# Mixture-of-experts feed-forward: the next shared block's weights moved into the last routed tiles, weight splits in pieces, four gather buffers

## The chip, the cores and the metric

The kernel runs on one core of one Trainium2 chip. A core has TensorE (PE in the rows; its weight loads are PEld), VectorE (DVE), ScalarE (ACT), GpSimd (POOL) and SyncE (SP), which run at the same time and meet at semaphores. SP, ACT and POOL also issue transfers (DMA). The metric is the device time of one execution in microseconds (us).

## The reference

Two layers; each adds to the stream `x` (16 sequences of 100 tokens, 512 wide) a cross-attention over a context of 361 rows and a mixture-of-experts feed-forward. The change touches the feed-forward alone:

```python
probs = softmax(x @ router);  top_w, top_i = top_k(probs, 2);  top_w /= sum(top_w)
routed = sum over the 2 chosen of 8 experts: top_w * (silu(x @ gate_e) * (x @ up_e)) @ down_e      # 512 -> 352 -> 512
shared = silu(x @ sw_gate) * (x @ sw_up) @ sw_down      # 1408 wide in layer 0; 704 wide, with biases, in layer 1
x = x + tanh(g_ffn) * (routed + shared * sigmoid(x @ shared_gate))    # the sigmoid in layer 0 only
```

## The kernel before

**Precision.** Every f32 operand is split into an f16 high part (ScalarE, a scaled copy) and an f16 low part (VectorE: scaled value minus the high part). `product` (line 1616) does three matmul passes for each product. So weights that arrive by DMA have to be split by ScalarE, then by VectorE, before TensorE can use them.

**Feed-forward of one layer.** The 1600 tokens are 13 tiles of 128 (`TT`), or four chunks of 400 (`CW`). The shared network is cut into blocks of up to 384 hidden columns: four blocks in layer 0 (`NBLK[0]`), two in layer 1. A block has *units*, one for each chunk and 128 hidden columns: 12 units, or 8 in block 1 of layer 0, which is 256 wide. For a unit TensorE does 24 matmuls of 400 columns (gate, then up), ScalarE does SiLU (line 873) and the high part of h (866), VectorE multiplies (1446; 1442 in layer 1) and takes the low part of h (1429). After its units a block is *combined*: for each of 13 token tiles TensorE does the down product (1850; nine matmuls, six in block 1) into one of four PSUM banks and VectorE adds it to `x` (1467), which frees the bank. In the last block of layer 0 the next layer's normalisation and transposes (`add_and_norm`) are woven into the combination.

**Routed tiles.** Block 0 runs first, with the routing tables made beside it. Then come 20 routed tiles (`NTILE`) of 256 slots, each with one expert's weights. For tile i TensorE does 72 matmuls gate and up (three groups m = 0, 1, 2 of hidden columns), transposes the rows of tile i+1 (1869) and does the down product (1894, 18 matmuls, which for q = 0 needs h's low part of m = 0, 1, 2 in turn). VectorE makes h (1505) and its low part (1497), ScalarE SiLU (907) and high part (901). Beside that both split the three pieces of the next expert's weights (gate, up, down: ScalarE 889, VectorE 1484): piece 2 of tile i at the start of tile i, piece 0 of tile i+1 after m = 0, piece 1 of tile i+1 at the very end, after the split of the gathered rows (894, 1490). Weights land in two staging areas in turn, `wproj` and `wst` (in `work`). ScalarE stores the results to `ys_d`.

**After the tiles.** Line 857 and line 1419 split block 1 in one instruction each, of 4608 or 4352 columns, when the last tile is done; the split of block k+1 stands between the units and the combination of block k. SP loads each block into `wst` when the block before it is split. The routed results come back by gathers (POOL, line 603: two indirect DMAs for a token tile) into two buffers `rows[0]`, `rows[1]`; VectorE adds them to `x` (1403, two instructions for a token tile) in the units of the *last* block, one tile a unit from unit 2 on and two a unit from unit 9 on, and only then is the buffer gathered into again. In layer 1 the bias of the down product is added to all of `x` by one instruction (1520) ahead of the combination of block 0.

All order is written out by hand in each engine's program. An engine's instructions run in the order written.

## Time and profile before

| | us |
|---|---|
| median of 3 runs | 2102.76 (2101.98 to 2106.15) |
| the profiled execution | 2103.53 |
| its span in the profile | 2101.5 |
| TensorE busy | 1920.3 (91% of the span) |
| VectorE busy | 1218.4 (58%) |
| ScalarE busy | 832.5 (40%) |
| GpSimd busy | 449.5 (21%) |

TensorE is busy most of the span, so what matters is where it is idle, and where its granted clock falls. The page gives a mean granted clock of 0.971 of full speed.

### The profile page before, as it was taken

How to read it: one execution, taken by the hardware profiler on the slowest of the kernel's cores; microseconds unless marked ns; L12 is line 12 of the kernel's file. 1: busy time of each engine (PE TensorE's matmuls, PEld its weight loads, DVE VectorE, ACT ScalarE, POOL GpSimd, SP SyncE). 2: the span in 40 equal slices, each digit the busy share in tenths (PEclk: the TensorE clock that was granted, in tenths of full speed). 3: DMA queues.
4: the chain of work that ended last, by engine and by line, in shares of the span. 5: the costliest groups of instructions: out<-in, count | busy, mean ns of one | idle time of the engine just before them, and what ended most of it. 6: DMA issues, size and time to landing. Idle time of an engine off the chain costs nothing.

```text
span 2101.5 us, 41682 instructions
## 1 busy us (share of the span) xinstructions
PE 1920.3 (91%) x16171; PEld 1344.7 (64%) x16171; DVE 1218.4 (58%) x2201; ACT 832.5 (40%) x1597; POOL 449.5 (21%) x492
## 2 busy tenths in 40 slices
PE   2989999999999999789978899999999989999987
PEld 1456666664657777545434688888885547777743
DVE  5645555555556666432565477766766566666644
ACT  3422122113336666422223455555553315666620
POOL 0011111103121111100154333333312222111033
PEclk9999999998999999899989999999999999999999
DMA  5010101102236667330030011000002116666534
GB/s 178 1 43 30 43 30 33 41 2 96 101 99 244 249 249 245 134 111 14 21 114 5 29 39 34 28 28 28 28 0 83 58 74 241 246 238 240 178 105 131
DMA packets 52965, 204.60 MB, mean 97 GB/s; under 512 B 10700, under 2 KB 15564, under 8 KB 46712
## 3 DMA queue, kind: packets, MB, share of 16 engines
q1 hardware_dynamic: 28104, 146.31, 19.3%
q0 software_dynamic: 10560, 34.61, 5.8%
q10 hardware_dynamic: 14192, 22.11, 2.8%
q8 instruction: 83, 1.36, 0.3%
q14 instruction: 26, 0.21, 0.0%
HBM read 171.95 MB, written 31.06 MB: 97 GB/s over the span
## 4 chain that ended last, share of the span: by engine, by line
PE 74%; DVE 9%; ACT 9%; issue 4%; DMA 2%; ACTq 1%; POOL 1%; DVEq 0%; POOLq 0%; SPq 0%
PE psum L1616 48%; PE psum L1969 5%; PE psum L1850 5%; PE psum L1954 5%; PE psum L1960 3%; DVE work L1484 3%; ACT work L889 2%; PE psum L1739 2%; ACT big L894 2%; PE psum L1724 2%; DMA big<-ys_d,offset 2%; DVE work L1419 1%; PE psum L1750 1%; ACTq L761 1%; ACT work L979 1%
## 5 line engine op out<-in xcount | busy, mean ns | idle before, releaser
L1616 PE MATMUL psum<-big,work 128*128 128x256 f16 (+1 forms) x2880 | 321.2, 273 | 27.4 <-DVE work L1484 24.1
L1616 PEld LDWEIGHTS psum<-big,work 128*128 128x128 f16 (+1 forms) x2880 | 289.9, 106 | 67.6 <-issue 42.6
L1616 PE MATMUL psum<-nT_hi,work 128*128 128x400 f16 (+1 forms) x1088 | 213.3, 338 | 20.9 <-DVE work L1419 20.0
L979 ACT ACTIVATE work<-psum,cols 100x361 f32<-100x361 f32 x256 | 143.6, 564 | 109.5 <-DVE cols L1582 108.2
L1850 PE MATMUL psum<-work,big 128*128 128x512 f16 (+3 forms) x663 | 155.9, 395 | 32.4 <-DVE x L1467 21.1
L1969 PEld LDWEIGHTS psum<-work 128*100 128x100 f32 (+1 forms) x1536 | 166.5, 168 | 14.2 <-DVE work L1574 5.0
L1582 DVE TENSOR_REDUCE cols<-psum 100x1 f32<-100x361 f32 x256 | 134.1, 528 | 70.3 <-PE psum L1954 63.4
L1616 PEld LDWEIGHTS psum<-nT_hi,work 128*128 128x128 f16 (+1 forms) x1088 | 110.2, 102 | 99.7 <-DVE work L1419 21.0
L1616 PE MATMUL psum<-work,wproj 128*128 128x361 f16 x960 | 159.4, 322 | 11.8 <-issue 5.3
L1969 PE MATMUL psum<-work 128*100 128x32 f32 (+1 forms) x1536 | 166.8, 245 | 1.1 <-DVE work L1574 0.2
L1616 PE MATMUL psum<-wproj,work 128*128 128x512 f16 (+3 forms) x1152 | 163.5, 302 | 2.9 <-DVE work L1558 2.9
L1894 PE MATMUL psum<-work,big 128*128 128x512 f16 (+1 forms) x720 | 162.5, 379 | 1.2 <-DVE big L1497 1.2
L1954 PE MATMUL psum<-work 128*100 128x361 f16 x768 | 161.0, 326 | 0.7 <-ACT work L970 0.6
L1850 PEld LDWEIGHTS psum<-work,big 128*128 128x128 f16 (+3 forms) x663 | 66.6, 102 | 116.9 <-issue 29.6
L1616 PEld LDWEIGHTS psum<-work,wproj 128*128 128x128 f16 x960 | 92.9, 99 | 69.5 <-issue 7.1
L1616 PEld LDWEIGHTS psum<-wproj,work 128*128 128x128 f16 (+1 forms) x1152 | 96.2, 109 | 63.0 <-DVE work L1558 3.4
L1484 DVE SCALAR_TENSOR_TENSOR work<-wproj,work 128x1408 f16<-128x1408 f32 (+1 forms) x60 | 100.0, 1670 | 61.2 <-ACT work L889 61.2
L1574 DVE COPY work<-psum 128x300 f32<-128x300 f32 x256 | 118.8, 464 | 26.6 <-PE psum L1960 18.6
L1484 DVE SCALAR_TENSOR_TENSOR work<-work 128x1408 f16<-128x1408 f32 (+1 forms) x60 | 100.1, 1669 | 57.7 <-ACT work L889 57.4
L1960 PE MATMUL psum<-ident,work 100*128 100x100 f32 x768 | 117.3, 262 | 8.5 <-ACT work L979 7.1
L636 POOL TENSOR_TENSOR work<-work 128x1444 f16<-128x1444 f32 x16 | 46.8, 2928 | 363.8 <-ACT work L800 363.8
L1894 PEld LDWEIGHTS psum<-work,big 128*128 128x128 f16 (+1 forms) x720 | 68.1, 97 | 80.1 <-DVE big L1497 20.4
(187 smaller groups left out, 3030.3 us busy)
## 6 DMA issues: line engine op xcount, KB each, us to landing
wproj<-in_w_expert SPq DMA_DIRECT2D x20, 2176.0 KB, 8.5
work<-in_w_expert SPq DMA_DIRECT2D x20, 2176.0 KB, 8.5
work<-in_ctxT SPq DMA_DIRECT2D x32, 722.0 KB, 4.1
ys_d<-big ACTq DMA_DIRECT2D x40, 512.0 KB, 2.9
xn_d<-norm SPq DMA_DIRECT2D x26, 256.0 KB, 2.0
big<-in_w_attn SPq DMA_DIRECT2D x6, 1024.0 KB, 12.8
work<-in_w_shared SPq DMA_DIRECT2D x2, 2176.0 KB, 8.5
x<-in_x SPq DMA_DIRECT2D x2, 1536.0 KB, 9.1
```

Of the source, the lines that this page charges most:

```text
L636: nc.gpsimd.tensor_tensor(ctx_p[b % 2][1], ctx_f, ctx_p[b % 2][0], ALU.subtract).then_inc(ctx_split, 1)
L889: nc.scalar.activation(wsp[par][0][:, p0:p1], wstage[staged][:, p0:p1], ACT.Copy, scale=WS).then_inc(gw_hi, 1)
L979: nc.scalar.activation(pr[h % NS][0:S, 0:SK], psum[0:S, pl.bank(f"s{h}"), 0:SK], ACT.Exp, bias=nmax[0:S, h % NS:h % NS + 1], accum_out=den ...
L1484: nc.vector.scalar_tensor_tensor(out=wsp[par][1][:, p0:p1], in0=wstage[staged][:, p0:p1], scalar=WS, in1=wsp[par][0][:, p0:p1], op0=ALU.mu ...
L1574: nc.vector.tensor_copy(pT[h % 2], psum[:, pl.bank(f"pT{h}"), 0:3 * S].rearrange("p (t s) -> p t s", t=3)).then_inc(pT_ready, 1)
L1582: nc.vector.reduce_max(nmax[0:S, h % NS:h % NS + 1], psum[0:S, h % NS, 0:SK], AX_X, negate=True).then_inc(nmax_ready, 1)
L1616: ins = nc.tensor.matmul(dst, stationary(sh, k), moving(mh, k), start=n == 0, stop=n == total - 1)
L1850: ins = nc.tensor.matmul(psum[0:tn, 4 + t % 4, :], hT[sh][0:mn, m, t * P:t * P + tn], wsp[par][mh][0:mn, 2 * bn + m * D:2 * bn + (m + 1) * D],
L1894: ins = nc.tensor.matmul(psum[:, 4 + q, :], hg[sh][0:mn, m, q * P:(q + 1) * P], w[mh][0:mn, 2 * GN + m * D:2 * GN + (m + 1) * D], start=n ...
L1954: ins = nc.tensor.matmul(psum[0:S, h % NS, 0:SK], q1[par][sh][:, h, :], k1[par][mh][:, h // 4, :], start=n == 0, stop=n == 2)
L1960: ins = nc.tensor.transpose(psum[:, pl.bank(f"pT{h}"), t * S:(t + 1) * S], pr[h % NS][0:S, t * P:(t + 1) * P], ident[0:S, 0:S])
L1969: ins = nc.tensor.matmul(psum[0:S, 4, h * HD:(h + 1) * HD], pT[h % 2][0:tn, t, :], v1[par][0:tn, t, (h // 4) * HD:(h // 4 + 1) * HD], star ...
```

## The change

1. **Block 1's weights come early.** `staged(1)` is `wproj`, so SP loads block 1 when the last-but-one tile's weights are split. Block 2 follows into `wst` when the last tile's are split.
2. **Splits in pieces.** Every shared block is split in three pieces (gate, up, down), each with its own count in `w_hi` and `w_split`. Block 1's pieces stand in the last tile, one after each group m. TensorE waits for gate and up singly at unit 0, and for the down piece before the combination.
3. **In every tile** the piece 1 of the next expert moves from the end to behind m = 1, on ScalarE and VectorE.
4. **Four gather buffers**: `rows` and `y`, with four landing semaphores; POOL's loop is written out.
5. **Additions spread** (`ADDS`): in layer 0 the routed results are added in block 2's twelve units, and the 13th in block 3's unit 0. In layer 1 ten are added in block 1's units 2 to 11 and three behind the first three additions of its combination. Because `stage1[0]` lies on `y`, SP waits for all 13 additions ahead of the next attention's weights.
6. **Layer 1's bias** is added a token tile at a time, behind block 0's additions.

```diff
@@ -91,6 +91,10 @@
+ADDS = ([(2, t) for t in range(TT - 1)] + [(3, 0)],
+        [(1, t + 2) for t in range(TT - 3)] + [(1, None)] * 3)
@@ -306,6 +310,18 @@
+        def split_before(layer, k):
+            return 3 * (k - 1 + (NBLK[0] - 1) * layer)
+        def staged(k):
+            return wstage[0] if k == 1 else wst
+        def block_part(layer, k, i):
+            n = KC * BWIDTH[layer]
+            return i * n, (i + 1) * n if i < 2 else 2 * n + len(BT[layer][k]) * D
@@ -496,18 +513,18 @@
-                src = a[f"w_shared{layer}"]
+                src, dst = a[f"w_shared{layer}"], staged(k)
...
-                    sp.dma_start(wst[:, 0:WN], src[k]).then_inc(w_loaded, 16)
+                    sp.dma_start(dst[:, 0:WN], src[k]).then_inc(w_loaded, 16)
...
-                    sp.dma_start(columns(wst[:, 0:2 * BN], BW)[:, :, to:to + n],
+                    sp.dma_start(columns(dst[:, 0:2 * BN], BW)[:, :, to:to + n],
...
-                    sp.dma_start(wst[pt:pt + n, 2 * BN + mt * D:2 * BN + (mt + 1) * D],
+                    sp.dma_start(dst[pt:pt + n, 2 * BN + mt * D:2 * BN + (mt + 1) * D],
@@ -535,22 +552,27 @@
-                sp.wait_ge(gw_split, NTILE * len(PIECE) * (layer + 1))
+                sp.wait_ge(gw_split, (NTILE * (layer + 1) - 1) * len(PIECE))
...
+                if layer == 0:
+                    sp.wait_ge(gw_split, NTILE * len(PIECE))
+                    sp.wait_ge(w_loaded, LOADED[0][1])
...
-                    sp.wait_ge(w_split, k + first - 1 - layer)
+                    if k > 2:
+                        sp.wait_ge(w_split, split_before(layer, k))
...
-                    sp.wait_ge(w_split, 2)
+                    sp.wait_ge(w_split, split_before(0, 3))
+                    sp.wait_ge(y_used, TT)
...
-                    sp.wait_ge(w_split, NBLK[0] - 1)
+                    sp.wait_ge(w_split, split_before(0, NBLK[0]))
@@ -595,18 +617,18 @@
-                def fetch(numbers, par, src, count):
+                def fetch(numbers, par, src, count, into, landed):
...
-                        nc.gpsimd.indirect_dma_start(rows[par][:, n, :], None, src, bass.IndirectOffsetOnAxis(offset[:, par, n:n + 1], 0)).then_inc(gathered[par], 16)
+                        nc.gpsimd.indirect_dma_start(into[:, n, :], None, src, bass.IndirectOffsetOnAxis(offset[:, par, n:n + 1], 0)).then_inc(landed, 16)
...
-                    fetch(source[:, bass.ds(i * HALVES, HALVES)], par, xn_d, i + (1 + rounds))
+                    fetch(source[:, bass.ds(i * HALVES, HALVES)], par, xn_d, i + (1 + rounds), rows[par], gathered[par])
@@ -618,17 +640,13 @@
-                def gather_y(t, j, par, reuse=True):
-                    if reuse:
-                        pool.wait_ge(y_used, t + (TT * layer - 1))
-                    fetch(slot_u[:, bass.ds(t, 1), :].rearrange("p o n -> p (o n)"), par, ys_d, t + (1 + rounds + NTILE))
-                gather_y(0, 0, 0, False)
-                gather_y(1, 0, 1, False)
-                with pool.Fori(1, PAIRS) as j:
-                    gather_y(j * 2, j, 0)
-                    gather_y(j * 2 + 1, j, 1)
-                gather_y(TT - 1, PAIRS, 0)
+                def gather_y(t):
+                    if t >= 4:
+                        pool.wait_ge(y_used, t - 3 + TT * layer)
+                    fetch(slot_u[:, t, :], t % 4, ys_d, t + (1 + rounds + NTILE), (rows + y)[t % 4], y_gathered[t % 4])
+                for t in range(TT):
+                    gather_y(t)
@@ -850,11 +868,12 @@
-                def split_hi(k, par, reuse=None):
+                def split_hi(k, par, i, reuse=None):
+                    p0, p1 = block_part(layer, k, i)
...
-                    nc.scalar.activation(wsp[par][0][:, 0:WL[layer]], wst[:, 0:WL[layer]], ACT.Copy, scale=WS).then_inc(w_hi, 1)
+                    nc.scalar.activation(wsp[par][0][:, p0:p1], staged(k)[:, p0:p1], ACT.Copy, scale=WS).then_inc(w_hi, 1)
@@ -910,10 +929,13 @@
+                        if following and m == 1:
+                            piece_hi(par, 1 - par, 1)
+                        if not following:
+                            split_hi(1, 1, m)
...
-                        piece_hi(par, 1 - par, 1)
@@ -938,10 +960,10 @@
-                split_hi(1, 1)
...
-                    split_hi(k + 1, (k + 1) % 2, k - 1)
+                    for i in range(3):
+                        split_hi(k + 1, (k + 1) % 2, i, k - 1)
@@ -1396,11 +1418,10 @@
-                    par = t % 2
-                    done = NTILE // 2 * (layer + 1) + t // 2 + 1 + (PAIRS + 1 - par) * layer
-                    dve.wait_ge(gathered[par], 32 * done)
+                    plan["blk", layer, ADDS[layer][t][0] - 1].free_after(dve, f"d{t}")
+                    dve.wait_ge(y_gathered[t % 4], 32 * (t // 4 + 1 + (TT + 3 - t % 4) // 4 * layer))
...
-                        link(nc.vector.scalar_tensor_tensor(out=x[:, t, :], in0=rows[par][:, c, :], scalar=rt[:, 2 + c, t:t + 1],
+                        link(nc.vector.scalar_tensor_tensor(out=x[:, t, :], in0=(rows + y)[t % 4][:, c, :], scalar=rt[:, 2 + c, t:t + 1],
@@ -1414,9 +1435,10 @@
-                def split_low(k, par):
-                    dve.wait_ge(w_hi, k + first - layer)
-                    nc.vector.scalar_tensor_tensor(out=wsp[par][1][:, 0:WL[layer]], in0=wst[:, 0:WL[layer]], scalar=WS, in1=wsp[par][0][:, 0:WL[layer]],
+                def split_low(k, par, i):
+                    p0, p1 = block_part(layer, k, i)
+                    dve.wait_ge(w_hi, split_before(layer, k) + i + 1)
+                    nc.vector.scalar_tensor_tensor(out=wsp[par][1][:, p0:p1], in0=staged(k)[:, p0:p1], scalar=WS, in1=wsp[par][0][:, p0:p1],
@@ -1449,9 +1471,8 @@
-                        if k == last and u >= 2:
-                            for t in (u - 2,) if u < 9 else (2 * u - 11, 2 * u - 10):
+                        for t in range(TT):
+                            if ADDS[layer][t] == (k, u):
@@ -1468,11 +1489,21 @@
+                    def bias(t):
+                        pl.free_after(dve, f"d{t}")
+                        link(nc.vector.scalar_tensor_tensor(out=x[:, t, :], in0=bias_d[:], scalar=gate[:, 3:4], in1=x[:, t, :], op0=ALU.mult, op1=ALU.add))
...
+                        if layer and k == 0 and t:
+                            bias(t - 1)
+                        if ADDS[layer][min(t + TT - 3, TT - 1)] == (k, None) and t < 3:
+                            add_experts(t + TT - 3)
+                    if layer and k == 0:
+                        bias(TT - 1)
@@ -1505,20 +1536,18 @@
-                        if following and m == 0:
-                            piece_low(i + 1, par, 1 - par, 0)
+                        if following and m < 2:
+                            piece_low(i + 1, par, 1 - par, m)
+                        if not following:
+                            split_low(1, 1, m)
...
-                        piece_low(i + 1, par, 1 - par, 1)
...
-                if layer:
-                    link(nc.vector.scalar_tensor_tensor(out=x[:], in0=bias_d[:].unsqueeze(1).to_broadcast([P, TT, D]), scalar=gate[:, 3:4],
-                                                        in1=x[:], op0=ALU.mult, op1=ALU.add))
@@ -1528,10 +1557,10 @@
-                split_low(1, 1)
...
-                    split_low(k + 1, (k + 1) % 2)
+                    for i in range(3):
+                        split_low(k + 1, (k + 1) % 2, i)
@@ -1810,8 +1839,11 @@
-                        if k == 0 and u == 0:
-                            pe.wait_ge(first_split, 3 * layer + n + 1)
+                        if u == 0:
+                            if k:
+                                pe.wait_ge(w_split, split_before(layer, k) + n + 1)
+                            else:
+                                pe.wait_ge(first_split, 3 * layer + n + 1)
@@ -1835,6 +1865,8 @@
+                    else:
+                        pe.wait_ge(w_split, split_before(layer, k) + 3)
```

Three places in the order. First VectorE in a tile of layer 0 that another follows (tile 18), before:

```order
L1505 TENSOR_TENSOR big<-psum,big 128x256 [waits gh_split,gsil_ready]
L1484 SCALAR_TENSOR_TENSOR work<-work 128x1408 [waits gw_hi]
L1505 TENSOR_TENSOR big<-psum,big 128x256 [waits gh_split,gsil_ready]
L1497 TENSOR_TENSOR big<-big 128x256 [waits gh_hi]
L1505 TENSOR_TENSOR big<-psum,big 96x256 [waits gh_split,gsil_ready]
L1497 TENSOR_TENSOR big<-big 128x256 [waits gh_hi]
L1497 TENSOR_TENSOR big<-big 96x256 [waits gh_hi]
L1490 TENSOR_TENSOR big<-psum,big 128x4x128 [waits xg_hi] x2
L1484 SCALAR_TENSOR_TENSOR work<-work 128x1408 [waits gw_hi]
```

and with the change (lines 1515, 1536, 1528, 1521 are the old 1484, 1505, 1497, 1490):

```order
L1536 TENSOR_TENSOR big<-psum,big 128x256 [waits gh_split,gsil_ready]
L1515 SCALAR_TENSOR_TENSOR work<-work 128x1408 [waits gw_hi]
L1536 TENSOR_TENSOR big<-psum,big 128x256 [waits gh_split,gsil_ready]
L1528 TENSOR_TENSOR big<-big 128x256 [waits gh_hi]
L1515 SCALAR_TENSOR_TENSOR work<-work 128x1408 [waits gw_hi]
L1536 TENSOR_TENSOR big<-psum,big 96x256 [waits gh_split,gsil_ready]
L1528 TENSOR_TENSOR big<-big 128x256 [waits gh_hi]
L1528 TENSOR_TENSOR big<-big 96x256 [waits gh_hi]
L1521 TENSOR_TENSOR big<-psum,big 128x4x128 [waits xg_hi] x2
```

The second 1408-column split stood last, behind the rows' split; it now stands ahead of the third product and of two low parts of h.

Next VectorE in the last tile of layer 0, before (1419 is the whole split of block 1, the row after it would be block 1's first unit):

```order
L1484 SCALAR_TENSOR_TENSOR work<-work 128x1536 [waits gw_hi]
L1505 TENSOR_TENSOR big<-psum,big 128x256 [waits gh_split,gsil_ready] x2
L1497 TENSOR_TENSOR big<-big 128x256 [waits gh_hi]
L1505 TENSOR_TENSOR big<-psum,big 96x256 [waits gh_split,gsil_ready]
L1497 TENSOR_TENSOR big<-big 128x256 [waits gh_hi]
L1497 TENSOR_TENSOR big<-big 96x256 [waits gh_hi]
L1419 SCALAR_TENSOR_TENSOR work<-work 128x4608 [waits w_hi]
```

and with the change (1441 is the split of a piece, 1468 block 1's first unit):

```order
L1515 SCALAR_TENSOR_TENSOR work<-work 128x1536 [waits gw_hi]
L1536 TENSOR_TENSOR big<-psum,big 128x256 [waits gh_split,gsil_ready]
L1441 SCALAR_TENSOR_TENSOR work<-wproj,work 128x1536 [waits w_hi]
L1536 TENSOR_TENSOR big<-psum,big 128x256 [waits gh_split,gsil_ready]
L1528 TENSOR_TENSOR big<-big 128x256 [waits gh_hi]
L1441 SCALAR_TENSOR_TENSOR work<-wproj,work 128x1536 [waits w_hi]
L1536 TENSOR_TENSOR big<-psum,big 96x256 [waits gh_split,gsil_ready]
L1528 TENSOR_TENSOR big<-big 128x256 [waits gh_hi]
L1441 SCALAR_TENSOR_TENSOR work<-wproj,work 128x1024 [waits w_hi]
L1528 TENSOR_TENSOR big<-big 96x256 [waits gh_hi]
```

The one split of 4608 columns behind the tile is now three inside it, the last of 1024 columns, and each has products and low parts of h queued behind it.

Last, SP's queue behind the routed tiles of layer 0, before:

```order
L506 DMA work<-in_w_shared 128x8x256 [waits gw_split]
L510 DMA work<-in_w_shared 128x512 x2
L506 DMA work<-in_w_shared 128x8x320 [waits w_split]
L506 DMA work<-in_w_shared 128x8x64
L510 DMA work<-in_w_shared 128x512 x2
L510 DMA work<-in_w_shared 64x512 x2
L506 DMA work<-in_w_shared 128x8x352 [waits w_split]
L506 DMA work<-in_w_shared 128x8x32
L510 DMA work<-in_w_shared 128x512 x2
L510 DMA work<-in_w_shared 96x512
L510 DMA work<-in_w_shared 32x512
L549 DMA big<-in_w_attn 128x2048 [waits w_split,y_stored1,y_stored0]
```

and with the change (523 and 527 are the old 506 and 510, 571 the old 549):

```order
L523 DMA wproj<-in_w_shared 128x8x256 [waits gw_split]
L527 DMA wproj<-in_w_shared 128x512 x2
L523 DMA work<-in_w_shared 128x8x320 [waits w_loaded,gw_split]
L523 DMA work<-in_w_shared 128x8x64
L527 DMA work<-in_w_shared 128x512 x2
L527 DMA work<-in_w_shared 64x512 x2
L523 DMA work<-in_w_shared 128x8x352 [waits w_split]
L523 DMA work<-in_w_shared 128x8x32
L527 DMA work<-in_w_shared 128x512 x2
L527 DMA work<-in_w_shared 96x512
L527 DMA work<-in_w_shared 32x512
L571 DMA big<-in_w_attn 128x2048 [waits w_split,y_used,y_stored1,y_stored0]
```

Block 1 goes to `wproj` and block 2 no longer waits for a shared block's split (`w_split`) but for the last tile's (`gw_split`); the attention weights also wait for `y_used`.

## Rows read from the trace of the kernel before

**Rows 1.** Stretches: bounds, length, busy (count) of PE, PEld, DVE, ACT, POOL, clock, DMA.

```profile
610.95:865.46 254.51, 243.07 (x1863) 187.26 (x1863) 160.43 (x209) 155.41 (x247) 46.65 (x70) 1.00 0.65 232
...
1734.15:1989.93 255.78, 243.08 (x1862) 185.60 (x1863) 161.38 (x209) 155.42 (x247) 43.61 (x70) 1.00 0.66 231
...
888.40:923.65 35.25, 35.25 (x192) 19.67 (x193) 6.92 (x13) 7.01 (x15) 3.09 (x5) 0.92 0.30 90
```

**Rows 2.** Timeline of tile 17: start, us, engine, line, operation [idle before <- releaser].

```profile
838.42 8.03 PE L1616 MATMUL psum<-big,work 128*128 128x256 f16 x72 [0.58 <-DVE work L1484]
839.14 1.48 ACT L889 ACTIVATE work<-work 128x1536 f16<-128x1536 f32 x1 [0.66 <-ACT big L922]
840.65 1.76 DVE L1484 SCALAR_TENSOR_TENSOR work<-work 128x1536 f16<-128x1536 f32 x1 [2.36 <-ACT work L889]
...
843.87 0.38 ACT L907 ACTIVATE big<-psum 128x256 f32<-128x256 f32 x1 [0.97 <-PE psum L1616]
...
846.90 0.42 DVE L1505 TENSOR_TENSOR big<-psum,big 96x256 f32<-96x256 f32 x1 [1.68 <-ACT big L907]
...
847.16 4.05 PE L1894 MATMUL psum<-work,big 128*128 128x512 f16 x18
...
850.04 1.63 DVE L1484 SCALAR_TENSOR_TENSOR work<-wproj,work 128x1408 f16<-128x1408 f32 x1 [0.46 <-ACT work L889]
...
851.95 0.81 PE L1616 MATMUL psum<-big,work 128*128 128x256 f16 x6 [0.73 <-DVE work L1484]
```

**Rows 3.** Timeline, layer 0, from the last tile to block 1.

```profile
883.38 4.96 DVE L1419 SCALAR_TENSOR_TENSOR work<-work 128x4608 f16<-128x4608 f32 x1 [8.13 <-ACT work L857]
...
888.40 1.51 PE L1616 MATMUL psum<-nT_hi,work 128*128 128x400 f16 x4 [10.24 <-DVE work L1419]
...
895.43 0.57 DVE L1446 TENSOR_TENSOR big<-psum,big 128x400 f32<-128x400 f32 x1 [7.09 <-PE psum L1616]
```

**Rows 4.** Timeline, layer 1, from the last tile to block 1.

```profile
2012.40 1.51 PE L1616 MATMUL psum<-nT_hi,work 128*128 128x400 f16 x4 [9.77 <-DVE work L1419]
...
2018.93 0.63 DVE L1442 SCALAR_TENSOR_TENSOR big<-psum,bias_gu,big 128x400 f32<-128x400 f32 x1 [6.59 <-PE psum L1616]
```

**Rows 5.** Timeline, layer 0, combinations of block 1 and of block 2.

```profile
928.97 4.96 DVE L1419 SCALAR_TENSOR_TENSOR work<-work 128x4608 f16<-128x4608 f32 x1 [3.36 <-ACT work L857]
...
934.73 13.74 PE L1850 MATMUL psum<-work,big 128*128 128x512 f16 x54 [5.74 <-DVE x L1467]
...
1008.22 17.76 PE L1850 MATMUL psum<-work,big 128*128 128x512 f16 x81 [3.15 <-DVE x L1467]
```

**Rows 6.** Timeline, layer 0, block 3 and its combination.

```profile
1025.91 0.85 PE L1616 MATMUL psum<-nT_hi,work 128*128 128x400 f16 x4
...
1030.18 0.57 DVE L1446 TENSOR_TENSOR big<-psum,big 128x400 f32<-128x400 f32 x1 [3.42 <-PE psum L1616]
...
1086.85 12.42 PE L1850 MATMUL psum<-work,big 128*128 128x512 f16 x45 [11.32 <-DVE big L1446]
...
1094.37 0.74 DVE L1467 SCALAR_TENSOR_TENSOR x<-psum,shared,x 128x512 f32<-128x512 f32 x1
```

**Rows 7.** Timeline, layer 1, the last combination.

```profile
2078.36 19.58 PE L1850 MATMUL psum<-work,big 128*128 128x512 f16 x81 [6.99 <-DVE x L1467]
```

**Rows 8.** Timeline, layer 1, the combination of block 0.

```profile
1702.67 7.14 DVE L1520 SCALAR_TENSOR_TENSOR x<-bias_d,cols,x 128x6656 f32<-128x6656 f32 x1
...
1710.74 20.76 PE L1850 MATMUL psum<-work,big 128*128 128x512 f16 x81 [5.21 <-DVE x L1467]
```

**Rows 9.** DMA issues between 938 and 965 us: KB each, us to landing.

```profile
big<-in_w_attn SPq DMA_DIRECT2D x2, 1024.0 KB, 8.4
```

**Rows 10.** A gather's issue on POOL; then lines 603 and 1403 (ns min/median/max).

```profile
884.01 5.15 POOL L603 DMA_INDIRECT big<-ys_d,offset  x1 [0.30 <-issue]
...
L603 POOL DMA_INDIRECT big<-ys_d,offset x52: 945/995/5149, 882.7 to 2071.5; - x52
...
L1403 DVE SCALAR_TENSOR_TENSOR x<-big,rt,x x52: 741/752/753, 1039.3 to 2076.2; 128x512 f32<-128x512 f32 x52
```

7 lines of the change are left out of this document (3 added, 4 removed).

## The prediction, made before the changed kernel was run

> **What bounds the kernel now.** I read the stretches first, to see which stages keep TensorE busy and at which clock. In a loop of nineteen tiles it is busy 243.07 of 254.51 us in layer 0 and 243.08 of 255.78 in layer 1, both at a granted clock of 1.00: 13.40 and 13.46 us a tile, of which only some 0.6 is idle. The units of block 1 are at 0.92 [rows 1]. So the large holes are between stages, and I went to the timeline for the idle time in front of TensorE's rows. Six places stand out: 10.24 us ahead of block 1 in layer 0 [rows 3] and 9.77 in layer 1 [rows 4], both until VectorE's split; 5.74 and 3.15 in the combinations of blocks 1 and 2 [rows 5]; 11.32 ahead of block 3's combination [rows 6]; 6.99 in the last combination [rows 7]; 5.21 behind the bias [rows 8]. Where a long hole ends, TensorE runs at the lower of its levels (1.2 instead of 2.4 GHz) for a while: from its start to the first product of a unit it takes 895.43 - 888.40 = 7.03 us, against 1030.18 - 1025.91 = 4.27 after a hole-free start [rows 3, 6]. So a hole costs its length and 2.76 us more. After only 3.15 us idle, 81 matmuls took 17.76 [rows 5], while after 6.99 and 5.21 they took 19.58 and 20.76 [rows 7, 8].
>
> **A unit's and a tile's pace.** Eight units took 35.25 us with that loss in it [rows 1], so a unit takes (35.25 - 2.76) / 8 = 4.06. In a combination nine matmuls are 17.76 / 9 = 1.97 [rows 5].
>
> **1. The moved piece, in 38 tiles.** Today piece 1 is the last link before the next tile (850.04 + 1.63, then 851.95) and TensorE waits 0.58 to 0.73 for it [rows 2]. That wait goes. What is late next is the low part of h of m = 1: ScalarE starts SiLU of m = 1 at 5.45 after the tile's start; with the high part of m = 0 behind it, piece 1 starts at 6.06 and ends at 7.43 (1.48 x 1408 / 1536 = 1.36); VectorE then needs 1.54 (1.63 less the overlap of neighbours) and can begin the third product at 9.00, where today it begins at 846.90 - 838.42 = 8.48 [rows 2]. The low parts behind it come 0.52 later, and so does the end of the down product. The matmuls overlap (18 of them take 4.05, a pitch of 0.21), so the next tile can begin 0.17 before that end. Per tile: 0.60 + 0.17 - 0.52 = 0.25 gained; I take 0.22 for the loop's own registers and waits, times 38 is **8.4 us**. ScalarE's piece ends at 7.43, before it must take SiLU of m = 2 at 8.03, so it is hidden there. Bounds: all idle time gone, 38 x 0.63 = 24 gained; VectorE's whole 1.63 in front of the low parts, 38 x (0.77 - 1.63) = 33 lost. I stay near the rows' timing, which puts both engines' work in real gaps.
>
> **2. Block 1 early.** *Layer 0.* The load is issued a tile earlier, 13.4 us before today's, so it is there. In the last tile (start 865.46, the end of the stretch [rows 1]) the pieces sit between the products. A piece of 1536 columns costs ScalarE 1.4 and VectorE 1.7 net (1.48, 1.76 [rows 2]). VectorE finishes piece 1 at 9.2, the low part of m = 1 at 9.9, piece 2 (1024 columns, 1.1) at 11.0, the low part of m = 2 at 11.4; twelve matmuls follow, the last ends 2.93 later, at 14.4. Today it ends at 888.40 - 10.24 - 865.46 = 12.7 [rows 3], so this tile grows by 1.7. But block 1 starts at 14.2 instead of 22.94, 8.7 earlier, and at the full clock (2.76): **11.5 us**. *Layer 1.* The last piece has 1536 columns: start at 15.0 instead of 2012.40 - 1989.93 = 22.47, and 2018.93 - 2012.40 = 6.53 falls to 4.27 [rows 4]: 7.5 + 2.2 = **9.7 us**. Bounds for each: nothing gained if all pieces stood in a row (then only ScalarE and VectorE overlap, some 3 gained), and 13 if the tile did not grow.
>
> **3. Splits of blocks 2 and 3 in pieces.** VectorE waits 3.36 for all of ScalarE's split today [rows 5], which at 1.4 a piece is 4.1 to 4.2; now it starts after the first piece, 2.7 earlier, and its three pieces take 5.1 instead of 4.96. So its first addition, which frees a bank, comes 2.5 earlier. The hole of 5.74 becomes 3.2, after which the clock stays up in rows 5: 54 matmuls take 13.74 today and 54 x 17.76 / 81 = 11.84 at full pace, 1.9 to 2.1 more. **4.6 us** (2.5 to 4.6). For block 2 the same 2.5, less 0.5 because an addition pair (2 x 0.75 [rows 10]) now stands before the split: **2.0 us** (0 to 2.5).
>
> **4. Gathers and additions, layer 0.** In a unit of block 2 VectorE has 0.57 + 0.57 + 1.5 = 2.6 of 4.06 us; the cover is there, if the gathers are. Four are made before block 2 begins; each later one is asked for four units (16 us) ahead of its use, and a gather needs two descriptor writes of 1.0 [rows 10] and has the other 14 us to land. Block 3 is then free of additions after unit 0: its units end at 1025.91 + 12 x 4.06 = 1074.6, the last product at 1075.4, the first combined tile at 1077.5, where VectorE's first addition is at 1094.37 today [rows 6]. That is 16.9. It starts today with four tiles waiting and will now be paced by TensorE for a while, for which I take off 1.5 (an estimate; between 0 and 4 x 1.97 = 7.9): **15.4 us**. The attention weights are now asked for behind the 13th addition, at 6.6 into block 3, and take 8.4 [rows 9], so they are there at 15.0; ScalarE takes them behind SiLU of unit 3, at about 15.4. That cover is thin, but 2 us more would only use ScalarE's idle time.
>
> **5. Layer 1's last block.** Block 1 starts, at full clock, the equivalent of 2012.40 + 2.26 = 2014.66. Twelve units (48.7) and 13 x 1.97 = 25.6 end at 2089.0; today TensorE ends at 2078.36 + 19.58 = 2097.94 [rows 7]. The three additions inside the combination cost VectorE 3 x 1.5 while four banks are free: **9.0 us** (4 to 9.0).
>
> **6. The bias.** 7.14 us on VectorE between block 0's units and its combination go [rows 8]. TensorE needs no pause: 13 x 1.97 = 25.6 from 1697.6 (1710.74 less the idle 5.21 and four tiles), the end at 1723.2 instead of 1710.74 + 20.76 = 1731.50. VectorE's addition and bias, 1.5 a tile, fit under 1.97, but two biases stand at the end, ahead of the rows' low parts: 8.4 - 1.0 = **7.4 us** (5 to 8.4).
>
> **The sum.** 8.4 + 11.5 + 9.7 + 4.6 + 2.0 + 15.4 + 9.0 + 7.4 = 68.0. The profiled execution took 2103.53, 0.8 above the median of 2102.76, so 2035.5 there and 2034.8 against the median. I say **2035**.
>
> **Rivals.**
> - *The tile pays for the moved piece.* If the low parts come 1.04 late instead of 0.52, 38 tiles lose 10 instead of gaining 8.4: 2053. For it: VectorE now has two long splits in a row with only short work between. Against: 160.43 of 254.51 us busy [rows 1] leave room.
> - *The gathers don't keep up.* Then VectorE stalls in block 2 as in block 3 today, and terms 4 and most of 5 are lost: about 2060. Against it, the 16 us of lead.
> - *GpSimd holds VectorE up.* One descriptor write lasted 5.15 us, from 884.01, until VectorE's split of 883.38 was over (888.34) [rows 3, 10]. The other way round, if each of two writes of 1.0 held up an addition, a unit of block 2 would need 4.6 instead of 4.06 and twelve of them 7 us: 2042. Against: 52 additions took 741 to 753 ns, none held up [rows 10]. The Trainium skill (SBUF — State Buffer, section "SBUF: two separate sides") says that the port pair of VectorE and GpSimd is an exclusive lock in which whoever comes first blocks the other. The trace agrees for the write that waited, and not for the additions; by that rule the sum would be 2042.
> - *The clock is lost all the same*, since TensorE pauses some 3 us in all within the last tile: 2.8 + 2.2 + 2.0 back, 2042. Against: 3.15 us idle did no harm [rows 5].
> - *Slower.* The tile's new pause of 0.5 us before the down product, with the pauses already there, makes the clock fall in every tile. A fall costs 2.3 to 2.8 [rows 3, 4]; 38 x 2.76 = 105 gives 2140, slower than before. It decides from 1.8 us a tile (68 / 38). Against: the clock is 1.00 with today's pauses [rows 1], and the total pause shrinks.
>
> **How the numbers follow.** Forecast 0.70; the tile pays 0.12; gathers 0.06; GpSimd 0.05; clock lost 0.04; slower 0.03. All but the last are faster by over 0.2% (4.2 us, about what can be told from no change): faster 0.96, within it 0.01, slower 0.03. Range: tiles as good as half their upper bound and other terms full, 2035 - 16 = 2019; upwards it takes in the tile rival and a few us of small misses, 2056.
>
> **What would show it.** Right: tiles of 13.15 to 13.25 us; block 1 starting some 15 us after the last tile's start with no hole in front and SiLU of its first gate about 2 us later; holes of 3.2 and about 1.2 in the two combinations; units of 4.06 throughout blocks 2 and 3 with no VectorE wait on a gather; no 7 us bias. Wrong: tiles of 13.4 or more with TensorE idle before the second third of the down product (the old line 1894); VectorE waiting on `ys_d` gathers or ScalarE on the attention weights in block 3; a clock under 0.97 in any block's first unit.

## The result, and the profile after

The changed kernel took 2036.01 us (median of 4 runs, 2033.02 to 2037.55), the kernel before 2102.91 beside it (4 runs): a ratio of 0.9678, 95% interval [0.9665, 0.9691]. The forecast was 2035, in a range of 2019 to 2056. The profiled execution took 2036.56, its span is 2034.7 instead of 2101.5: 66.8 us less. The page has, busy us and share of the span:

```profile
PE 1914.9 (94%) x16171; PEld 1345.6 (66%) x16171; DVE 1211.7 (60%) x2221; ACT 832.2 (41%) x1605; POOL 447.1 (22%) x492
```

TensorE's busy time is as before but for 5 us; what went is its idle time. The groups of instructions show it: TensorE's idle time just before each group, with its releaser, at the end of the row (L1645 is the helper of the products, L1926 the down product of a tile, L1882 the combination).

```profile
L1645 PE MATMUL psum<-big,work 128*128 128x256 f16 (+1 forms) x2880 | 322.6, 273 | 4.3 <-DVE big L1521 4.3
L1645 PE MATMUL psum<-nT_hi,work 128*128 128x400 f16 (+1 forms) x1088 | 209.4, 334 | 0.3 <-issue 0.3
L1926 PE MATMUL psum<-work,big 128*128 128x512 f16 (+1 forms) x720 | 171.0, 382 | 13.7 <-DVE big L1528 13.7
L1882 PE MATMUL psum<-work,big 128*128 128x512 f16 (+3 forms) x663 | 149.4, 384 | 5.2 <-DVE x L1488 4.5 <-issue 0.7
```

In the trace of before the same four groups (there of the lines 1616, 1616, 1894 and 1850) were idle before themselves for

```profile
L1616 PE MATMUL psum<-big,work 128*128 128x256 f16 (+1 forms) x2880 | 321.2, 273 | 27.4 <-DVE work L1484 24.1 <-DVE big L1490 3.2
L1616 PE MATMUL psum<-nT_hi,work 128*128 128x400 f16 (+1 forms) x1088 | 213.3, 338 | 20.9 <-DVE work L1419 20.0 <-DVE big L1446 0.5 <-issue 0.3
L1894 PE MATMUL psum<-work,big 128*128 128x512 f16 (+1 forms) x720 | 162.5, 379 | 1.2 <-DVE big L1497 1.2
L1850 PE MATMUL psum<-work,big 128*128 128x512 f16 (+3 forms) x663 | 155.9, 395 | 32.4 <-DVE x L1467 21.1 <-DVE big L1446 11.3
```

So the waits for splits (24.1 in the tiles, 20.0 ahead of block 1) are gone, those of the combinations fell from 32.4 to 5.2, and the tiles' down product now waits 13.7 us in all instead of 1.2, for the low part of h.

**The tile loops**, in the columns of [rows 1], and two tiles of layer 0 on TensorE with VectorE's third product of the second, to hold against [rows 2]:

```profile
610.91:858.67 247.76, 243.19 (x1863) 187.07 (x1864) 157.19 (x209) 155.00 (x246) 49.66 (x70) 1.00 0.69 245
1692.67:1941.84 249.17, 244.81 (x1862) 188.00 (x1863) 157.11 (x209) 155.01 (x245) 49.78 (x69) 0.99 0.69 246
...
832.61 8.02 PE L1645 MATMUL psum<-big,work 128*128 128x256 f16 x72
...
842.38 3.42 PE L1926 MATMUL psum<-work,big 128*128 128x512 f16 x15 [0.23 <-DVE big L1528]
845.64 8.03 PE L1645 MATMUL psum<-big,work 128*128 128x256 f16 x72
...
854.61 0.41 DVE L1536 TENSOR_TENSOR big<-psum,big 96x256 f32<-96x256 f32 x1
```

Nineteen tiles take 247.76 instead of 254.51 us, 13.04 each, and 249.17 instead of 255.78. TensorE waits only 0.23 in a tile, ahead of the second third of the down product, and the next tile's first product starts in the tail of the last matmul.

**From the last tile to the end of layer 0**, on TensorE, and VectorE's first addition of block 3's combination:

```profile
868.68 0.82 PE L1926 MATMUL psum<-work,big 128*128 128x512 f16 x3 [1.34 <-DVE big L1528]
870.15 4.36 PE L1926 MATMUL psum<-work,big 96*128 96x512 f16 x12 [0.65 <-DVE big L1528]
...
915.48 14.74 PE L1882 MATMUL psum<-work,big 128*128 128x512 f16 x54 [3.31 <-DVE x L1488]
...
988.02 17.76 PE L1882 MATMUL psum<-work,big 128*128 128x512 f16 x81 [1.20 <-DVE x L1488]
...
1057.46 0.75 DVE L1488 SCALAR_TENSOR_TENSOR x<-psum,shared,x 128x512 f32<-128x512 f32 x1 [1.07 <-PE psum L1882]
```

The hole of 10.24 us ahead of block 1 [rows 3] is gone, and 1.34 + 0.65 inside the last tile stand in its place; 5.74 and 3.15 [rows 5] became 3.31 and 1.20; the 11.32 of [rows 6] are gone, and block 3's first addition comes at 1057.46 instead of 1094.37. Layer 1's two combinations of [rows 7, 8] run through (the one of block 0 as 117 matmuls from 1663.26 in 25.69 us):

```profile
2005.47 25.69 PE L1882 MATMUL psum<-work,big 128*128 128x512 f16 x117
```

But the clock was not at rest. Behind the 3.31 us 54 matmuls took 14.74 us where 11.84 would be full pace, and twelve in the last tile 4.36. The stretches show the granted clock (the last but two of the columns) at 870 to 872, 918 to 920 and, where it is back, 922 to 924:

```profile
870.00:872.00 2.00, 1.85 (x5) 0.74 (x6) 0.09 (x1) 0.35 (x1) 0.00 (x0) 0.50 1.03 325
...
918.00:920.00 2.00, 2.00 (x6) 0.75 (x5) 0.75 (x1) 0.00 (x0) 0.00 (x0) 0.50 1.06 390
...
922.00:924.00 2.00, 2.00 (x11) 0.94 (x10) 1.08 (x2) 0.00 (x0) 0.00 (x0) 1.00 0.49 155
```

**Where the 66.8 us went.** From marker to marker of both traces (first product of a unit or tile on VectorE or TensorE), gains in us; the third column is a second profiled execution of the same changed kernel (the seventh experiment below, span 2029.7). In the row "4" the last marker is the first product of layer 1's queries.

| step | predicted | profiled | second execution |
|---|---|---|---|
| 1 the tiles | 8.4 | 6.8 + 8.2 | 15.0 |
| 2 block 1 early, layer 0 | 11.5 | 10.0 | 11.6 |
| 2 the same, layer 1 | 9.7 | 9.8 | 9.8 |
| 3 block 1 to 2 | 4.6 | 1.4 | 2.6 |
| 3 block 2 to 3 | 2.0 | 1.9 | 1.9 |
| 4 block 3, norm, first queries | 15.4 | 14.0 | 15.5 |
| 5 layer 1's last block | 9.0 | 8.9 | 8.9 |
| 6 bias | 7.4 | 7.2 | 7.3 |
| clock in layer 1's first tile | none | -1.6 | -1.7 |
| sum | 68.0 | 66.6 | 70.9 |

The sums lie 0.2 and 0.9 us from the differences of the spans (66.8 and 71.8); the rest is outside the changed stages. The predicted sum came out; two kinds of term in it did not, and they cancelled.

### The profile page after: what moved, and what is told of

Its sections match the earlier page's. It is cut to its first block and busy times, and to the rows that moved or that the text cites. A ratio compares the mean times of both kernels' runs of the same rounds, so it can differ in the third digit from the quotient of the medians.

```text
span 2034.7 us, 41678 instructions
## 1 busy us (share of the span) xinstructions
PE 1914.9 (94%) x16171; PEld 1345.6 (66%) x16171; DVE 1211.7 (60%) x2221; ACT 832.2 (41%) x1605; POOL 447.1 (22%) x492
## 5 line engine op out<-in xcount | busy, mean ns | idle before, releaser
L1645 PE MATMUL psum<-big,work 128*128 128x256 f16 (+1 forms) x2880 | 322.6, 273 | 4.3 <-DVE big L1521 4.3
L1645 PEld LDWEIGHTS psum<-big,work 128*128 128x128 f16 (+1 forms) x2880 | 293.7, 106 | 36.1 <-DVE big L1521 4.7
L1645 PE MATMUL psum<-nT_hi,work 128*128 128x400 f16 (+1 forms) x1088 | 209.4, 334 | 0.3 <-issue 0.3
L1926 PE MATMUL psum<-work,big 128*128 128x512 f16 (+1 forms) x720 | 171.0, 382 | 13.7 <-DVE big L1528 13.7
L1645 PE MATMUL psum<-work,wproj 128*128 128x361 f16 x960 | 160.9, 324 | 10.3 <-issue 5.3
L1645 PE MATMUL psum<-wproj,work 128*128 128x512 f16 (+3 forms) x1152 | 163.5, 302 | 2.9 <-DVE work L1587 2.9
L1645 PEld LDWEIGHTS psum<-nT_hi,work 128*128 128x128 f16 (+1 forms) x1088 | 109.5, 101 | 76.1 <-issue 3.2
L1882 PE MATMUL psum<-work,big 128*128 128x512 f16 (+3 forms) x663 | 149.4, 384 | 5.2 <-DVE x L1488 4.5
L1645 PEld LDWEIGHTS psum<-work,wproj 128*128 128x128 f16 x960 | 93.5, 100 | 68.9 <-issue 8.0
L1645 PEld LDWEIGHTS psum<-wproj,work 128*128 128x128 f16 (+1 forms) x1152 | 96.3, 110 | 63.0 <-DVE work L1587 3.4
L1926 PEld LDWEIGHTS psum<-work,big 128*128 128x128 f16 (+1 forms) x720 | 66.8, 98 | 102.4 <-DVE big L1528 43.6
L1882 PEld LDWEIGHTS psum<-work,big 128*128 128x128 f16 (+3 forms) x663 | 65.2, 100 | 84.7 <-issue 12.6
```

The source lines that it names most:

```text
L1645: ins = nc.tensor.matmul(dst, stationary(sh, k), moving(mh, k), start=n == 0, stop=n == total - 1)
L1882: ins = nc.tensor.matmul(psum[0:tn, 4 + t % 4, :], hT[sh][0:mn, m, t * P:t * P + tn], wsp[par][mh][0:mn, 2 * bn + m * D:2 * bn + (m + 1) * D],
L1926: ins = nc.tensor.matmul(psum[:, 4 + q, :], hg[sh][0:mn, m, q * P:(q + 1) * P], w[mh][0:mn, 2 * GN + m * D:2 * GN + (m + 1) * D], start=n ...
```

## The experiments

Each ran 5 times beside the kernel before. Ratios are to the kernel before; the changed kernel has 0.9678 and, run again, 0.967.

### 1 and 2. The moved piece, put back, and alone

On ScalarE and VectorE alike (VectorE's part shown), in the changed kernel:

```diff
-                        if following and m < 2:
+                        if following and m == 0:
                             piece_low(i + 1, par, 1 - par, m)
...
                         rows_low(i + 1)
+                        piece_low(i + 1, par, 1 - par, 1)
```

and the reverse of it in the kernel before. Expected, of the first and of the second:

> The changed kernel, with piece 1 of the next tile's weights put back behind the last part of h, on both engines. Reading of the trace: a tile became 13.04 instead of 13.40 us, so about 37 tiles lose 0.36 each, 13 us: 2049. Rival, the term of the prediction: 0.22 in each of 38 tiles, 8.4 us: 2044.5. The first would show the tile loops at 13.40 us a tile, the second at 13.25.

> The kernel before, with only the move of piece 1 between the products of m = 1. If the tile's gain belongs to this move alone: 2102.9 - 13.5 = 2089.5, tiles of 13.04 us. Rival, the prediction's term: 2094.5. A third: part of the gain came from what stands around the loop in the changed kernel (the gathers' buffers, the load of block 1), then 2095 or more here while putting it back costs 13.

Measured: put back 2051.57, ratio 0.9757 [0.9744, 0.9771]; alone 2087.25, ratio 0.9933 [0.9919, 0.9946], which is 15.2 us below the 2102.4 of before. Between the same two products (tile 0's first and the last tile's third) putting it back costs 6.70 in layer 0 and 8.25 in layer 1; alone it gains 6.71 and 8.23. With the piece back, the wait is back:

```profile
868.20 8.02 PE L1645 MATMUL psum<-big,work 128*128 128x256 f16 x72 [0.70 <-DVE work L1514]
```

What follows: the move is worth 15.0 us by itself and depends on nothing else in the change. The prediction's 8.4 is little more than half of that.

### 3. Block 1's pieces behind the last tile

```diff
-                        if not following:
-                            split_low(1, 1, m)
...
                 tile(NTILE - 1, NTILE // 2 - 1, 1, False)
+                for i in range(3):
+                    split_low(1, 1, i)
```

> The changed kernel, with block 1's weights split in the same three pieces, but all behind the last routed tile (they are loaded just as early). ScalarE then begins 13.85 us into the last tile, VectorE's first piece is there at 16.8, the first product 21.1 us after the tile's start at full clock: 1.1 us later than now in layer 0 and 1.9 in layer 1, and 2.7 more in each if the hole of some 4 us costs the clock. So 2039 to 2044.5, and I expect the clock to go: 2044. Rival, the prediction's bound for pieces in a row (some 3 us of the gain left in each layer): 15 us lost, 2051.

Measured: 2042.18, ratio 0.9715 [0.9701, 0.9728], some 8 us above the changed kernel. In layer 0:

```profile
873.28 3.80 ACT L876 ACTIVATE work<-wproj 128x1536 f16<-128x1536 f32 x3 [0.52 <-DMA work<-in_w_shared]
874.80 4.56 DVE L1441 SCALAR_TENSOR_TENSOR work<-wproj,work 128x1536 f16<-128x1536 f32 x3 [5.57 <-ACT work L876]
...
876.70 1.49 PE L1645 MATMUL psum<-nT_hi,work 128*128 128x400 f16 x4 [4.57 <-DVE work L1441]
```

VectorE starts with ScalarE's first piece done, and TensorE with VectorE's first. So the hole is 4.57 us, not 10.24: early load and pieces together (no run parts the two) make 5.6 + 6.0 us, over half of term 2's 21 us, and the place among the products the rest. The prediction's bound for this arrangement ("some 3 gained") had left out that the up product needs its piece only 2 us after the gate product.

### 4. VectorE waits for all of ScalarE's pieces (blocks 2 and 3)

```diff
-                    dve.wait_ge(w_hi, split_before(layer, k) + i + 1)
+                    dve.wait_ge(w_hi, split_before(layer, k) + (3 if k > 1 else i + 1))
```

> The changed kernel, where for blocks 2 and 3 VectorE waits for all three of ScalarE's pieces before its first one; nothing else moves. The prediction gave the overlap 4.6 + 2.0 = 6.6 us. Reading of the trace: the combination of block 1 loses the clock in both cases, so it costs only the 2.8 us there, and 2.5 in block 2's: 5.3, 2041.5. Rival: block 2's hole of then 3.7 us costs the clock too, 2.0 more: 2043.5.

Measured: 2041.97, ratio 0.9712 [0.9699, 0.9725]. The two combinations:

```profile
919.04 13.91 PE L1882 MATMUL psum<-work,big 128*128 128x512 f16 x54 [6.06 <-DVE x L1488]
...
993.01 17.76 PE L1882 MATMUL psum<-work,big 128*128 128x512 f16 x81 [3.47 <-DVE x L1488]
```

Holes of 6.06 and 3.47 instead of 3.31 and 1.20; from block 1's first product to block 2's it is 3.0 us more than in the second execution, to block 3's 2.3 more. 5.3 us, as read from the trace. The holes alone are 2.75 and 2.27 of it; the clock falls behind 3.31 and behind 6.06 us alike (54 matmuls 13.62 in the second execution, 13.91 here), and 3.47 us of pause do not cost it in block 2's combination, just as 3.15 did not [rows 5].

### 5 and 6. Two buffers, and two buffers with the additions in the last block

```diff
-        y_gathered = [sem(f"y_gathered{i}") for i in range(4)]
+        y_gathered = [sem(f"y_gathered{i}") for i in range(2)]
...
-                    if t >= 4:
-                        pool.wait_ge(y_used, t - 3 + TT * layer)
+                    if t >= 2:
+                        pool.wait_ge(y_used, t - 1 + TT * layer)
```

> The changed kernel with two buffers for the gathered results instead of four; the additions stay spread over blocks as they are. Before the change 13 pairs of additions took 53.8 us with two buffers (12 intervals of 4.48 us), a unit takes 4.06. So in layer 0 VectorE slips by some 5 us over block 2, and in layer 1 by 4 over the units and a few us more in the combination, where three pairs must follow each other at 4.5 us: 11 us in all, 2047. Rival: the position of the additions alone made the gain, nothing lost (2036 to 2038). The other rival: two buffers lose all that terms 4 and 5 gained, 23 us, 2059.

The sixth has, besides:

```diff
+ADDS = tuple([(k, min(t + 2, (t + 11) // 2)) for t in range(TT)] for k in (3, 1))
```

> The changed kernel with both undone: two buffers for gathered results, and the additions in the last block of each layer, at the units where they stood. Layer 0 loses the 15.4 us of term 4 and layer 1 the part of its 9.0 that came from the additions: 22 to 24 us, 2059. Rival: what was gained at layer 0's end is partly given back there by the lower clock after it, so only 21 us come back, 2057. Were it as much as with two buffers alone, the number of buffers would be all of it.

Measured: two buffers 2036.69, ratio 0.969 [0.967, 0.9709], no difference from four; with the additions in the last block 2058.09, ratio 0.9788 [0.9766, 0.981]. My expectation of 11 us for the buffers fell. VectorE in block 2 with two buffers, a product of a unit and a pair of additions in turn, with the gathers' median us to landing below; and then four pairs in the sixth kernel's block 3, the first of them in a unit that has one pair, the others where two pairs stand in a unit:

```profile
954.06 0.57 DVE L1468 TENSOR_TENSOR big<-psum,big 128x400 f32<-128x400 f32 x1 [1.52 <-PE psum L1645]
...
955.09 1.52 DVE L1424 SCALAR_TENSOR_TENSOR x<-big,rt,x 128x512 f32<-128x512 f32 x2
...
958.12 0.57 DVE L1468 TENSOR_TENSOR big<-psum,big 128x400 f32<-128x400 f32 x1 [1.51 <-PE psum L1645]
...
big<-ys_d,offset POOLq DMA_INDIRECT x22, 3.5
```

```profile
1031.90 1.54 DVE L1422 SCALAR_TENSOR_TENSOR x<-big,rt,x 128x512 f32<-128x512 f32 x2 [4.46 <-DMA big<-ys_d,offset]
...
1060.28 1.54 DVE L1422 SCALAR_TENSOR_TENSOR x<-big,rt,x 128x512 f32<-128x512 f32 x2 [3.37 <-DMA big<-ys_d,offset]
...
1063.33 1.58 DVE L1422 SCALAR_TENSOR_TENSOR x<-big,rt,x 128x512 f32<-128x512 f32 x2 [0.31 <-DMA big<-ys_d,offset]
...
1068.13 1.54 DVE L1422 SCALAR_TENSOR_TENSOR x<-big,rt,x 128x512 f32<-128x512 f32 x2 [3.23 <-DMA big<-ys_d,offset]
```

With one pair a unit and two buffers, a buffer is free when its pair is added (955.09 + 1.52 = 956.61) and needed again two units after the pair's start (955.09 + 2 x 4.06 = 963.21), 6.6 us later. A gather's descriptors and landing (two writes of 1.0 us [rows 10], and 3.5) fit in. In block 3 of the sixth kernel they don't. The longest wait, 4.46, stands in a unit with one pair, while SP's loads for the next layer are under way: between 1024 and 1032 us the DMA engines are busy 0.84 of the time.

```profile
1024.00:1032.00 8.00, 8.00 (x49) 4.65 (x48) 2.65 (x6) 3.66 (x5) 4.73 (x6) 1.00 0.84 290
```

Another unit with one pair has a wait of 2.03, and the other five waits, 10.1 us in all, stand where two pairs share a unit. The 4.48 us a pair, from which I had worked, were a mean over all of this, and neither the loads nor the double pairs are there in block 2. In layer 1, where three pairs stand in the combination itself, two buffers cost VectorE waits of 0.53, 1.78 and 1.08 us and the end 0.9 us; that is all that the other two buffers bring. The sixth kernel loses 15.5 us over block 3 and 9.5 in layer 1 against the second execution (its median is 21.4 us above that of the fifth): with two buffers, terms 4 and 5 belong to the place of the additions. What four buffers would bring with the additions left in the last block was not run, so it is not shown that the place alone could have done it; there VectorE does wait for gathers, and more buffers might shorten those waits.

### 7. The changed kernel once more

> The changed kernel once more, unaltered, to see which parts of its time belong to the program and which to one execution: 2036. The waits should be equal to 0.02 us. If the clock's falls behind them are fixed by the program, the 12 matmuls of the last tile take 4.36 us again and the 54 of block 1's combination 14.74. If they are the execution's own, they differ: 2.77, and between 11.9 and 14.7, as in the other kernels that share these waits.

Measured: 2034.49, ratio 0.967 [0.9654, 0.9686]. Its trace, at the three places:

```profile
869.59 2.77 PE L1926 MATMUL psum<-work,big 96*128 96x512 f16 x12 [0.65 <-DVE big L1528]
...
913.33 13.62 PE L1882 MATMUL psum<-work,big 128*128 128x512 f16 x54 [3.31 <-DVE x L1488]
...
1687.64 9.69 PE L1645 MATMUL psum<-big,work 128*128 128x256 f16 x72 [2.69 <-DVE big L1521]
```

The waits are equal to the hundredth, the matmuls behind them not: 2.77 for 4.36, 13.62 for 14.74. Over the eight profiled kernels that have this hole of 3.31 us the 54 matmuls took 11.93, 13.30, 13.32, three times 13.62, 14.74 and 14.75. So what the clock gives or takes there is the execution's own, up to 2.9 us, and a term for it can only be a mean. At the third place it is the same each time: 9.69 us, and 9.64 in the first execution.

### 8 and 9. The split between the additions of the combination

`SPLIT_AT` is (0, 2, 4) in the eighth kernel and (0, 0, 1) in the ninth:

```diff
                     for t in range(TT):
+                        for i in range(3):
+                            if k and k < last and SPLIT_AT[i] == t:
+                                split_low(k + 1, (k + 1) % 2, i)
                         add(t)
```

> The changed kernel, with VectorE's three pieces of the next block's split put between the additions of a combination (ahead of additions 0, 2 and 4) instead of ahead of all of them; blocks 1 and 2 of layer 0. PSUM banks come free in time, so the holes of 3.31 and 1.20 us go, and with them the fall of the clock (14.74 for 54 matmuls, 11.84 at full speed): 7.4 us gained on the changed kernel, 2028.6. Rival: the clock falls there whatever the hole: 4.5 gained, 2031.5. Against both: if VectorE comes late to the next block's first unit because of it, the gain moves there and the block starts late.

> As the kernel with the split between the additions, but two pieces ahead of addition 0 and the third ahead of addition 1. In block 1's combination that leaves pauses of about 1.6 and 0.7 us in place of one of 3.31. If so short a pause keeps the clock: 1.0 + 2.9 there and 1.2 in block 2's, 5.1 gained, 2030.9. If the clock falls after 1.6 us too: 2.2 gained, 2033.8.

Measured: 2032.17, ratio 0.9651 [0.963, 0.9672], and 2030.28, ratio 0.9654 [0.9638, 0.9669]. The eighth, and below it the ninth, in block 1's combination:

```profile
907.51 8.07 PE L1884 MATMUL psum<-work,big 128*128 128x512 f16 x36
915.81 2.75 PE L1884 MATMUL psum<-work,big 128*128 128x512 f16 x12 [0.23 <-DVE x L1489]
918.79 1.46 PE L1884 MATMUL psum<-work,big 128*128 128x512 f16 x6 [0.23 <-DVE x L1489]
```

```profile
913.89 1.46 PE L1884 MATMUL psum<-work,big 128*128 128x512 f16 x6 [1.64 <-DVE x L1489]
916.22 10.64 PE L1884 MATMUL psum<-work,big 128*128 128x512 f16 x48 [0.87 <-DVE x L1489]
```

Full pace in both (6 matmuls 1.46, 48 in 10.64): behind pauses of 1.64 and 0.87 the clock stays, in the one execution seen. From block 1's first product to block 2's: 50.46 and 52.37 us, against 54.69 in the second execution and 55.82 in the first; to block 3's 74.20 and 74.27 against 75.56. So the eighth gains 4.2 + 1.4 here and the ninth 2.3 + 1.3. That the eighth isn't faster than the ninth as a whole has a part of its cause elsewhere in its profile: in layer 1's last tile, which neither edit touches, the clock fell behind the known pauses (1.10 and 1.71), and twelve matmuls read 5.30 where most kernels read 2.77, with block 1 2.95 us later. Whether its other four runs lost as much there is not known; they lie between 2026.12 and 2035.56, and the two kernels' intervals overlap.

```profile
1947.98 5.30 PE L1928 MATMUL psum<-work,big 96*128 96x512 f16 x12 [1.71 <-DVE big L1532]
```

### 10. Two of block 1's pieces behind the last part of h

```diff
-                        if not following:
+                        if not following and m == 0:
                             split_low(1, 1, m)
                     unit_low(IH - 1)
+                    if not following:
+                        split_low(1, 1, 1)
+                        split_low(1, 1, 2)
```

> The changed kernel, with only the first of block 1's three pieces inside the last tile (m = 0), and the other two behind the last part of h, ahead of the combination's evictions. The waits of the down product fall from 1.34 + 0.65 to some 0.9 us in layer 0 and from 1.10 + 1.70 to some 0.9 in layer 1; block 1's second gate product comes later than VectorE's second piece, so nothing new waits: 3 us gained, 2033. Rival: the two pieces come too late for the up product, the waits only move there: 2036. For comparison: all three behind lost 6.8 and 4.3 us in these two places.

Measured: 2028.79, ratio 0.964 [0.9627, 0.9653]; its interval lies below both of the changed kernel's ([0.9665, 0.9691] and [0.9654, 0.9686]). One wait of 0.61 us is left where there were two (the last tile of layer 0):

```profile
869.29 3.42 PE L1932 MATMUL psum<-work,big 128*128 128x512 f16 x15 [0.61 <-DVE big L1531]
```

From the tile loop's first product to block 1's first it takes 1.5 us less than in the second execution in layer 0 and 2.4 less in layer 1, 3.9 in all; the median fell by 5.7. The difference between 3.9 and 5.7 is less than the spread of either kernel's runs.

### 11. The last two biases behind the rows of tile 0

```diff
                 rows_low(0)
+                if layer:
+                    for t in (TT - 2, TT - 1):
+                        plan["blk", layer, 0].free_after(dve, f"d{t}")
+                        link(nc.vector.scalar_tensor_tensor(out=x[:, t, :], in0=bias_d[:], scalar=gate[:, 3:4], in1=x[:, t, :], op0=ALU.mult, op1=ALU.add))
                 tile(0, 0, 0)
```

> The changed kernel, with the last two of layer 1's thirteen bias additions behind the low parts of tile 0's rows instead of ahead of them. TensorE's pause ahead of tile 0 falls from 2.69 to some 1.6 us (1.1 gained), which was its length before the change, when the tile's 72 matmuls took 8.02 us; in the changed kernel they take 9.64 to 9.69 in every execution seen, the clock having fallen. If the clock stays: 2.7 gained, 2033.3. If the fall has another cause: 1.1, 2034.9.

Measured: 2031.67, ratio 0.9652 [0.9639, 0.9666]. Tile 0 of layer 1 in the kernel before, and in this one:

```profile
1734.15 8.02 PE L1616 MATMUL psum<-big,work 128*128 128x256 f16 x72 [1.62 <-DVE big L1490]
```

```profile
1690.38 8.02 PE L1647 MATMUL psum<-big,work 128*128 128x256 f16 x72 [1.62 <-DVE big L1519]
```

From block 0's first product to tile 0's it takes 81.64 us, 2.73 less than the 84.37 of the second execution: 1.1 of pause and 1.67 of clock, the first theory.

### 12. The three edits together

> The changed kernel with three edits together: VectorE's pieces between the additions of the combinations (4.5 to 7.4 us), two pieces behind the last part of h in the last tile (3), the last two biases behind the rows (1.1 to 2.7). If they add up: 2036 - 8.6 to 13.1, 2025, below both kernels. Rival: what one gives back another loses to the clock, since fewer pauses also put later ones elsewhere: 2030, no better than the split of pieces between additions alone.

Measured: 2022.76 (2019.63 to 2024.78), ratio 0.9606 [0.9592, 0.9621], against 0.967 [0.9654, 0.9686] for the changed kernel on the same chip: 11.7 us below it and 81.9 below the kernel before. By its markers it gains, on the second execution: 4.2 and 1.4 in the combinations, 1.5 and 2.4 around the last tiles, 2.5 at tile 0 of layer 1, 12.0 in all. They add up. The spans of the two profiled executions differ by 6.8 us only, because this one of the twelfth kernel was 2.8 us slower ahead of the first tile and 2.4 slower in layer 1's attention, which no edit touches; the medians of five runs differ by 11.7.

## Why the prediction was right, and where it wasn't

- **Term 1, the tiles: mis-sized**, 8.4 against 15.0 us (0.36 a tile in layer 0, 0.43 in layer 1, for 0.22). The mechanism is as told: the wait for the piece goes, the low part of m = 1 becomes late. The low part is also as late as was worked out (VectorE takes the third product 8.97 us into the tile, predicted 9.00, before 8.48). But TensorE is not held for those 0.52: its down product ends 13.19 after the tile's start (842.38 + 3.42 - 832.61), before at 12.79 [rows 2], 0.40 later. With the overlap of 0.17 that is 0.60 + 0.17 - 0.40 = 0.37; in layer 1, whose idle time was 0.67 a tile by [rows 1], 0.44. The missing 0.12 was slack that the prediction had put at nothing: before the change the low part of m = 1 was done at 847.24 + 0.41 - 838.42 = 9.23, and the matmul that needs it began only at about 9.4 (three matmuls of 0.21 behind 847.16). The 0.03 taken off for the loop and the 0.60 used for both layers have the same sign. Small errors, times 38. The low part, in the trace of before:

```profile
847.24 0.41 DVE L1497 TENSOR_TENSOR big<-big 128x256 f16<-128x256 f32 x1
```

- **Term 2: right in layer 1** (9.8 for 9.7), and in layer 0 to 0.1 us where the clock stays (11.6 for 11.5). In the first profiled execution it fell, 1.6 us. The rival "the clock is lost all the same" had this for every execution; it is so in some: two of nine lost it in layer 0's last tile, two of nine in layer 1's.
- **Term 3, block 1 to 2: the step "after which the clock stays up in rows 5" failed.** The hole is 3.31 as predicted (3.2), and the first addition as early. But one kept clock after 3.15 us had been taken for a threshold. Seven of eight executions lost 1.4 to 2.9 us behind it. The term is 1.4 and 2.6 in the two executions instead of 4.6, which was the upper end of its own range, with a price of 2.1 for the clock where the rows give 13.74 - 11.84 = 1.9. Block 2 to 3 came as told, 1.9.
- **Term 4 and 5: right** (15.5 before the clock took 1.5 ahead of the queries, and 8.9), units of 4.06 us, no wait for a gather, no wait for the attention weights. But the cover named for them, four gathers in advance, is hardly needed once the additions are spread: two buffers do, but for 0.9 us.
- **Term 6: the 7.2 us are there, a cost behind them was missed.** The two biases at the end were priced at 1.0 us of delay. They also stretch the pause ahead of tile 0 from 1.62 to 2.69, and there the clock falls each time: 1.67 more.
- **The range.** Its lower end was said to take the tiles at half their upper bound. Half of 24 us is only 3.6 more than 8.4, so that gives 2031; 2035 - 16 = 2019 takes all of the 24.
- **GpSimd and VectorE.** No addition was held beside a descriptor write: VectorE's 52 additions go from 737 to 754 ns in the changed kernel, and 16 of them began while a write was running. Layer 0's and layer 1's:

```profile
L1424 DVE SCALAR_TENSOR_TENSOR x<-big,rt,x x26: 737/749/753, 934.9 to 1011.3; 128x512 f32<-128x512 f32 x26
...
L1424 DVE SCALAR_TENSOR_TENSOR x<-big,rt,x x26: 737/750/754, 1970.2 to 2014.7; 128x512 f32<-128x512 f32 x26
```

The Trainium skill (SBUF — State Buffer, section "SBUF: two separate sides") has whichever of the two comes first block the other, where VectorE's operation has two SBUF inputs and GpSimd's reads SBUF. The additions read two tiles in SBUF, and beside them the trace shows no such thing in that direction; the time that the rule would have given, 2042, was not measured.

So the forecast of 2035 was met within 1 us, but with 6.6 us too little for the tiles and 8.0 too much elsewhere, nearly all of it where the clock fell (3.2 in block 1's combination, of which 2.9 are the clock's, 1.5 in the last tile, 1.5 ahead of the queries, 1.6 in tile 0). What each change removes is as told, but what the clock takes behind the pauses that stay was not, and that the total came so close is luck: two errors of opposite sign that have nothing to do with each other.
